# Second attention of a four-part transformer pipeline: probabilities as the stationary operand, tokens on partitions, and a new order of work in each block

### What does this kernel compute?

```python
x = x + attention0(layernorm(x), ctx)     # 16 heads of 64
x = x + moe_ffn(layernorm(x))             # top 2 of 8 experts, and a shared one
x = x + attention1(layernorm(x), ctx)     # the stage that is changed
x = x + ffn_fp8(layernorm(x))             # one scale over all tokens

def attention1(query, ctx):               # query (4, 1024, 256), ctx (4, 77, 192)
    Qp = query @ Wq + bq                  # Wq (256, 256)
    K = l2norm(ctx @ Wk + bk)
    V = ctx @ Wv + bv
    Q = l2norm(Qp)                        # then all three split into 16 heads of 16
    attn = softmax(einsum('bhqd,bhkd->bhqk', Q, K) * 16 ** -0.5)
    out = einsum('bhqk,bhkd->bhqd', attn, V)    # heads joined again: (4, 1024, 256)
    y = out @ Wo + bo + Qp
    return (y - mean(y)) / sqrt(var(y) + 1e-5) * gamma + beta
```

### What does the change do?

The product with the values is turned round. The probabilities of a chunk (keys on partitions, 128 tokens at a time) become stationary, and the values with a column for the sum of each head (17 columns a head) move, only those of the two or three heads that have rows in this chunk. The output has tokens on partitions and 8 heads of 17 columns for each 128 tokens, in four banks of `acc` in place of three. VectorE takes the reciprocal of the 16 x 8 sums per half and two token groups, and multiplies with a broadcast into `unit`; TensorE transposes `unit` back (`pe_turn_units`), and ScalarE copies it to `oT`. The reciprocal over 512 columns, the spreading products, the divisions and `act_raw` are gone, and the value tiles `va` and `vb` with them. The work of every engine within a block stands in a new order; the query's second transposition goes to the bank `proj`, at the last chunk.

```diff
+HEAD_COLS = DH3 + 1
+HEADS_OF = [range(c * P // KEYS, min(HH, -(-(c + 1) * P // KEYS))) for c in range(C3)]
+HEADS_AT = [sum(len(hs) for hs in HEADS_OF[:c]) for c in range(C3 + 1)]
+UNIT_COLS = HH * HEAD_COLS
+LATER_ROWS = 3
...
         k1T = [sb(f"k1T_{i}", [P, DC, CK], F32R) for i in range(2)]
-        va = sb("va", [P, B, DC, A_LAST + 1, A_COLS], F32)
-        vb = sb("vb", [P, B, DC, B_CHUNKS, B_COLS], F32)
+        vz = sb("vz3", [P, B, DC, HEADS_AT[C3], HEAD_COLS], F32)
         bo1, gamma = (sb(n, [P, D], F32) for n in ("bo1", "gamma"))
         bq1 = g["bq1"]
         beta = g["consts"][:, CONST_COLS:CONST_COLS + D]
...
-            return ((wide, score[0], score[1]), (acc[0], acc[1], acc[2]))[a][i]
-
         def tokens(a):
 
             return slice(2 * a * P, 2 * (a + 1) * P)
 
-        def pe_spread_last(pe, i, a):
-            at, rows = slice(SUM_AT[i], SUM_AT[i] + SUM_COLS[i]), SUM_ROWS[i]
-            pe.wait_ge(s["oinv_ready"], LAST + 1 + a)
-            if a == 0 and i == 0:
-                pe.wait_ge(s["oT_ready"], 3 * LAST)
-            if a == 1:
-                pe.wait_ge(s["acc_out"], 3 * LAST + i + 1)
-            pe.matmul(last_spread(i, a)[0:rows, tokens(a)], g["spread_sum"][i][at, :], oinv[at, tokens(a)], start=True, stop=True).then_inc(s["wide_mm"], 1)
+        def pe_turn_units(pe, n, f):
+            pe.wait_ge(s["unit_ready"], 2 * (DC * n + f) + 2)
+            for j in range(TJ):
+                last = pe.transpose(acc[2 * f][:, j * P:(j + 1) * P], unit[f][:, j, :], g["ident"][:, :])
+            last.then_inc(s["unit_mm"], 1)
+
+        def pe_turn_units_last(pe, a):
+            pe.wait_ge(s["unit_ready"], 2 * (DC * LAST + 1) + a + 1)
+            for j in (2 * a, 2 * a + 1):
+                last = pe.transpose(acc[2 + a][:, j * P:(j + 1) * P], unit[1][:, j, :], g["ident"][:, :])
+            last.then_inc(s["unit_mm"], 1)
 
         def pe_scores(pe, n, c):
             f, cc, rows = chunk(c)
...
 
         def pe_values(pe, n, c):
             f, cc, rows = chunk(c)
-            b = n // BPB
+            b, hs, at = n // BPB, HEADS_OF[cc], HEADS_AT[cc]
             pe.wait_ge(s["exp_done"], NC3 * n + c + 1)
             if c == 0 and n % BPB == 0:
                 pe.wait_ge(s["vab_out"], C3 * (b + 1))
-            p = prob[slot(n, c)][0:rows, :]
-            if cc <= A_LAST:
-                if cc == 0 and n:
-                    pe.wait_ge(s["acc_out"], 3 * (n - 1) + f + 1)
-                last = pe.matmul(acc[f][0:A_COLS, :], va[0:rows, b, f, cc, :], p, start=(cc == 0), stop=(cc == A_LAST))
-            if cc >= B_FIRST:
-                if f == 0 and cc == B_FIRST and n:
-                    pe.wait_ge(s["acc_out"], 3 * n)
-                last = pe.matmul(acc[DC][0:B_COLS, :], vb[0:rows, b, f, cc - B_FIRST, :], p, start=(f == 0 and cc == B_FIRST),
-                                 stop=(c == NC3 - 1))
+            if n == 0 and c == C3:
+                pe.wait_ge(s["vab_out"], len(SPREAD))
+            if n and cc == 0:
+                pe.wait_ge(s["oT_ready"], DC * (n - 1) + f + 1)
+            values = vz[0:rows, b, f, at:at + len(hs), :].rearrange("k h d -> k (h d)")
+            for j in range(TJ):
+                col = j % 2 * D
+                last = pe.matmul(acc[2 * f + j // 2][:, col + hs.start * HEAD_COLS:col + hs.stop * HEAD_COLS], prob[slot(n, c)][0:rows, j * P:(j + 1) * P],
+                                 values, start=(cc == 0 and j % 2 == 0), stop=(cc == C3 - 1), skip_group_check=True)
             last.then_inc(s["pv_mm"], 1)
 
         def pe_first_block(pe, c):
...
                     continue
                 if n < LAST and c in (0, 1):
                     pe_queries(pe, n + 1, c)
-                if n > 0 and c in (2, 3, 4):
-                    pe_spread(pe, n - 1, c - 2)
-                if n < LAST and c in (4, 5):
-                    pe_transpose_q(pe, n + 1, c - 4)
-                if n > 0 and c in (5, 6):
-                    pe_outputs(pe, n - 1, c - 5)
+                if c == 2:
+                    pe_turn_units(pe, n - 1, 1)
+                if c in (4, 6):
+                    pe_outputs(pe, n - 1, c // 2 - 2)
+                if n < LAST and c == 5:
+                    pe_transpose_q(pe, n + 1, 0)
+                if c == 7:
+                    pe_turn_units(pe, n, 0)
                 if n + 1 < LAST and c in (7, 8):
                     pe_transpose_x(pe, n + 2, c - 7)
+                if n < LAST and c == 9:
+                    pe_transpose_q(pe, n + 1, 1)
 
...
                 act.wait_ge(s["pv_mm"], NC3 * n + c - PROB_BUFFERS + 1)
             act.activation(prob[slot(n, c)][0:rows, :], score[c % 2][0:rows, :], ACT.Exp, scale=DH3 ** -0.5).then_inc(s["exp_done"], 1)
 
-        def act_raw(act, n, i):
-            rows, sums = SUM_ROWS[i], SUM_COLS[i]
-            act.wait_ge(s["pv_mm"], NC3 * n + ACC_AT[i] + 1)
+        def act_turned(act, n, f):
+            act.wait_ge(s["unit_mm"], DC * n + f + 1)
             if n:
-                act.wait_ge(s["oT_ready"], 3 * (n - 1) + i + 1)
-            act.activation(g["osum"][SUM_AT[i]:SUM_AT[i] + sums, :], acc[i][rows:rows + sums, :], ACT.Copy).then_inc(s["sums_out"], 1)
-            act.activation(oraw[i][0:rows, :], acc[i][0:rows, :], ACT.Copy).then_inc(s["acc_out"], 1)
+                act.wait_ge(s["proj_mm"], proj_count(n - 1, 1, 1))
+            act.activation(oT[:, f, :], acc[2 * f][:, :], ACT.Copy).then_inc(s["oT_ready"], 1)
+
+        def act_turned_last(act, a):
+            act.wait_ge(s["unit_mm"], DC * LAST + 2 + a)
+            act.activation(oT[:, 1, tokens(a)], acc[2 + a][:, tokens(a)], ACT.Copy).then_inc(s["oT_ready"], 1)
...
-                    act_raw(act, 0, 1)
+                    act_turned(act, 0, 0)
                 if c in (8, 9):
                     act_split(act, 2, 0, c - 8, xnT)
 
         def act_block(act, n):
             for c in range(NC3):
-                if n > 0 and c == 0:
-                    act_raw(act, n - 1, 2)
                 if c + 1 < NC3:
                     act_exp(act, n, c + 1)
                 elif n < LAST:
                     act_exp(act, n + 1, 0)
+                if c == 3:
+                    act_turned(act, n - 1, 1)
+                if n > 2 and c in (0, 3):
+                    act_last_norm(act, n - 3, c // 3)
                 if n < LAST and c in (1, 2):
                     act_squares(act, n + 1, c - 1)
-                if n < LAST and c == 3:
+                if n < LAST and c == 4:
                     act_unit_queries(act, n + 1)
-                if n > 2 and c in (1, 3):
-                    act_last_norm(act, n - 3, c // 2)
-                if c == 4:
-                    act_raw(act, n, 0)
-                if n < LAST and c in (4, 5):
-                    act_split(act, n + 1, 1, c - 4, qT[(n + 1) % 2])
-                if n + 1 < LAST and c == 5:
+                if n < LAST and c == 5:
+                    act_split(act, n + 1, 1, 0, qT[(n + 1) % 2])
+                if n + 1 < LAST and c == 6:
                     act_normalize(act, n + 2, 0)
                     act_normalize(act, n + 2, 1)
-                if c == 8:
-                    act_raw(act, n, 1)
+                if c == 7:
+                    act_turned(act, n, 0)
                 if n + 1 < LAST and c in (7, 8):
                     act_split(act, n + 2, 0, c - 7, xnT)
+                if n < LAST and c == 9:
+                    act_split(act, n + 1, 1, 1, qT[(n + 1) % 2])
 
...
-        def dve_inverse_sums(dve, n):
-            dve.wait_ge(s["sums_out"], 3 * (n + 1))
-            dve.reciprocal(oinv[0:SUM_END, :], g["osum"][0:SUM_END, :]).then_inc(s["oinv_ready"], 1)
-
-        def dve_inverse_sums_last(dve, a):
+        def dve_inverse(dve, n, f, a):
             if a == 0:
-                dve.wait_ge(s["sums_out"], 3 * (LAST + 1))
-            dve.reciprocal(oinv[0:SUM_END, tokens(a)], g["osum"][0:SUM_END, tokens(a)]).then_inc(s["oinv_ready"], 1)
...
-        def dve_divide(dve, n, i):
-            dve.wait_ge(s["wide_mm"], 3 * n + i + 1)
-            dve.wait_ge(s["acc_out"], 3 * n + i + 1)
-            if n:
-                dve.wait_ge(s["proj_mm"], proj_count(n - 1, 1, 1))
...
-            if i < DC:
-                last = dve.tensor_tensor(oT[0:A_ROWS, i, :], wide[0:A_ROWS, :], oraw[i][0:A_ROWS, :], ALU.mult)
-            else:
-                for f in range(DC):
-                    r = slice(f * HB * DH3, (f + 1) * HB * DH3)
-                    last = dve.tensor_tensor(oT[A_ROWS:P, f, :], wide[r, :], oraw[i][r, :], ALU.mult)
-            last.then_inc(s["oT_ready"], 1)
+                dve.wait_ge(s["pv_mm"], NC3 * n + C3 * (f + 1))
+            dve.reciprocal(unit_inv[:, f, 2 * a:2 * a + 2, :], unit_heads(f, a)[:, :, :, DH3]).then_inc(s["inv_ready"], 1)
+
+        def dve_unit(dve, n, f, a):
+            dve.wait_ge(s["inv_ready"], 2 * (DC * n + f) + a + 1)
+            if n and a == 0:
```

(157 more changed lines are left out.)

61 lines of the change are left out of this document (16 added, 45 removed).

### What does the profiler show before the change?

One profiled execution on the slowest core, in us unless ns is written; L12 is line 12 of the kernel. 1 busy time (PEld: TensorE's weight loads), 2 busy tenths in 40 slices (PEclk: granted clock), 3 DMA queues, 4 the chain that ended last, 5 costly groups with the idle time before them and its releaser, 6 DMA issues. The chain is left out here.

```text
span 977.3 us, 17919 instructions
## 1 busy us (share of the span) xinstructions
PE 899.7 (92%) x5526; PEld 754.6 (77%) x5526; DVE 765.7 (78%) x1841; ACT 545.2 (56%) x1487; POOL 364.7 (37%) x414
## 2 busy tenths in 40 slices
PE   6899999999999999999799898988999999999535
PEld 6899999999999988998798898976655555554224
DVE  7789788788879878887477676876578988867988
ACT  5667567567566654544344444454646555654377
POOL 3243334334324337666302014147456454311330
PEclk9999999999999999999999999997999999999758
DMA  9899970000100023432234344341111011000004
GB/s 310 280 313 311 326 225 0 0 0 0 33 0 2 1 75 115 128 116 103 78 120 137 121 145 138 119 125 44 44 33 49 12 39 43 1 1 1 0 3 170
DMA packets 52760, 91.84 MB, mean 94 GB/s; under 512 B 5351, under 2 KB 27600, under 8 KB 52688
## 3 DMA queue, kind: packets, MB, share of 16 engines
q1 hardware_dynamic: 46544, 74.16, 24.3%
q0 software_dynamic: 6144, 16.79, 5.3%
HBM read 34.56 MB, written 56.36 MB: 93 GB/s over the span
## 5 line engine op out<-in xcount | busy, mean ns | idle before, releaser
L527 POOL TENSOR_TENSOR prob<-prob,row_inv 128x462 f32<-128x462 f32 (+1 forms) x96 | 83.8, 875 | 178.8 <-DVE row_inv L703 178.7
L890 PE MATMUL acc<-u,probT 128*128 128x256 f32 (+1 forms) x960 | 134.2, 289 | 1.0 <-DVE u L715 1.0
L587 ACT ACTIVATE prob<-score,neg_max 128x77 f32<-128x77 f32 x512 | 121.2, 352 | 13.2 <-DVE neg_max L697 12.7
L843 PE MATMUL score<-m,xnT 128*128 128x462 f32 (+1 forms) x576 | 122.6, 350 | 0.0
L890 PEld LDWEIGHTS acc<-u,probT 128*128 128x128 f32 (+1 forms) x960 | 119.5, 189 | 1.9 <-DVE u L715 1.4
L843 PEld LDWEIGHTS score<-m,xnT 128*128 128x128 f32 x576 | 96.3, 188 | 5.8
L1227 PE MATMUL py<-w1T,hidT 128*128 x426 | 93.4, 355 | 0.0
L577 ACT ACTIVATE probT<-tr 128x512 fp32r<-128x512 f32 (+1 forms) x96 | 52.0, 545 | 66.2 <-PE tr L829 65.8
L1575 POOL DMA_INDIRECT dispatched<-xn,slots x64 | 69.2, 1081 | 43.8 <-DVEq L1360 26.5
L2051 PE MATMUL score<-qT,kbd 128*128 128x512 f32 (+1 forms) x240 | 79.3, 441 | 0.2 <-ACT prob L2152 0.2
L1227 PEld LDWEIGHTS py<-w1T,hidT 128*128 128x128 f32 x426 | 72.3, 192 | 0.1
(11 more groups left out here) (412 smaller groups left out, 2189.3 us busy)
## 6 DMA issues: line engine op xcount, KB each, us to landing
dispatched<-zeros SPq DMA_DIRECT2D x1, 33664.0 KB, 113.7
xn<-dispatched SPq DMA_DIRECT2D x71, 128.0 KB, 2.1
dispatched<-hid SPq DMA_DIRECT2D x71, 128.0 KB, 1.8
out<-x_res SPq DMA_DIRECT2D x7, 512.0 KB, 2.7
x_res<-in_x SPq DMA_DIRECT2D x1, 3072.0 KB, 16.7
consts<-in_L_ffn_W SPq DMA_DIRECT2D x8, 384.0 KB, 3.4
consts<-in_L_ffn_Ws SPq DMA_DIRECT2D x3, 384.0 KB, 3.9
x_res<-in_x SPq DMA_DIRECT2D x2, 512.0 KB, 9.0
```

The source lines that it names most:

```text
L527: gp.tensor_tensor(pr, pr, row_inv[t % 2][:, heads(k)].unsqueeze(2).to_broadcast([P, BANK_HEADS[k], KEYS]), ALU.mult).then_inc(prob_ready, 1)
L587: last = act.activation(prob[t % 2][:, h * KEYS:(h + 1) * KEYS], score_of(t, k)[:, n * KEYS:(n + 1) * KEYS], ACT.Exp, bias=neg_max[t % 2][ ...
L843: last = pe.matmul(score_of(t, k)[:, 0:BANK_HEADS[k] * KEYS], xnT[blk][i][:, dc, j * P:(j + 1) * P], m[w][:, dc, cols(k)], start=(n == 0 a ...
L890: last = pe.matmul(acc[t % 2][:, 0:D], probT[t % 2][i][0:rows, c, :], u[k][0:rows, c, :], start=(c == 0 and q == 0), stop=(c == KCH - 1 an ...
```

### How fast was the old version?

| What | Before |
|---|---|
| median of 3 runs | 982.31 us |
| the profiled execution: its time, its span | 979.25 us, 977.3 us |
| TensorE (PE) busy over the span | 899.7 us, 92% |
| VectorE (DVE) busy | 765.7 us, 78% |
| ScalarE (ACT) busy | 545.2 us, 56% |
| GpSimd (POOL) busy | 364.7 us, 37% |
| values product L2064, stretch 664 to 900 us: instructions, mean | 122, 592 ns |
| sums' reciprocal L2314 (DVE), the same stretch | 7, 3349 ns |
| division L2343 and L2347 (DVE), the same stretch | 14 each, 684 and 685 ns |
| copies of sums and raw outputs L2159 and L2160 (ACT), 512 columns | 589 to 595 ns each |
| query bias L2299, 128x512 out of an accumulator (DVE) | 14, 663 ns |

### What happened to the run time?

New time over old: 0.9593, so faster.

The changed kernel takes 941.81 us, the median of 10 runs (936.41 to 946.09), against 982.35 us for the kernel before on the same chips (10 runs): a ratio of 0.9593, with a 95% interval of 0.9565 to 0.9620. That is 40.5 us less. The forecast was 953 us, 941 to 968; the measured time is inside it by 0.8 us.

What follows compares the result with a forecast made beforehand. The prediction took TensorE to bound the changed stage: 26 us from seven blocks, 1 from the first and 4 at the end sum to 31 us saved, less possible new waits; it said 953 us, range 941 to 968.

Steps and rivals of the forecast that it cites:

- TensorE bounds the stage: In the changed stage TensorE is busy 29.79 of 30.00 us, VectorE 26.62 and ScalarE 18.11; TensorE stays the bound after.
- a product with few moving columns costs its weight load: Turned value products: 80 instructions a block, 128 stationary and 34 or 51 moving columns, at 0.11 us each, 8.8 us.
- the gate's products: Two gate products with 16 and 8 moving columns start every 0.22 us, 0.11 us each; the source of the price.
- The strongest way to a slower kernel: Value instructions cost 0.22 us each, 17.6 us a block, giving about 1020 us; slower by over 0.5% had chance 0.07.
- The saving of a block: On TensorE 13.4 us removed less 9.7 added saves 3.7 us a block; seven blocks give 26 us.
- new waits might eat up to 1 us a block: Closer coupling of VectorE's units with the next block may eat some of the saving, up to 1 us a block.
- The first block and the end: First block, without spreading products, gives 1 us; at the end 6 us shrink to about 2, giving 4 us.
- VectorE's share: VectorE loses a 3.35 us reciprocal and 2.7 us of divisions, gains about 2.5 us, and falls to about 23 us.

### Why was the prediction right, and where it fell short?

The forecast said faster, 953 us, and the kernel takes 941.8 us. The main cause: TensorE is full in the blocks, and its work in a block fell from 30.0 to 25.15 us, 4.9 us each, because the three spreading products went (3.05 us) and the turned value product is cheaper (10.98 to 8.66 us, less 0.86 us for transposing the result back); and the new order of work lets nearly all of it through. With the turned product under the old order the kernel took 959.0 us, so about 23 of the 40 us came that way and the order brought the other 17 (15 by the ratios). The direction and the mechanism were forecast; the size was not. The forecast added up 31 us where 40.5 came, and the range held the result by 0.8 us only, less than the scatter of the runs (936.4 to 946.1 us), so that it held is partly luck.

- **That TensorE bounds the stage** held. Freeing VectorE alone in the kernel before, by a reciprocal over 32 columns, took its busy time from 26.62 to 23.93 us in 30 and left the kernel at 981.0 us against 980.8. After the change TensorE is still busy 29.91 of 30 us.
- **That a product with few moving columns costs its weight load** held. It was priced at 0.11 us an instruction from the gate's products and measured 0.10: eight take 0.80 us with 51 columns and 0.81 us with 34, and padded to 96 columns still 0.81 us, with the kernel at 943.4 us. With one stationary column and 72 moving, six products of the second stage start 0.03 us apart, so the price is the 128 stationary columns'. The strongest way to a slower kernel, twice that price, did not happen. The Trainium skill, in "TensorE: Matmul & The Clock Gate", section "LDWEIGHTS (loading the stationary operand)", puts a load at its columns over 1.2 in ns; for 128 columns that is an estimate of 107 ns. The spacing in the trace, 100 to 102 ns, is 4 to 6% below it.
- **The saving of a block was too small**: 3.7 us forecast, 4.9 measured, and over seven blocks that is 8 of the 11 us missing. About 0.6 us is the price (8.2 us instead of 8.8). Another 0.65 us stand behind the old value products, which the forecast counted as 10.3 us of pure work though their spacing adds up to 10.98: on balance mostly 0.09 us ahead of each spreading product and 0.2 and 0.3 us ahead of two of the transposes, the same in all five blocks. Whether those are waits or what the next product costs is not shown. 0.4 us are shorter query projection and transposes. Against these three stand 0.4 us of new waits. Nearly 2 us more of the 11 are what the forecast left out of its own sum (982 - 31 = 951, and it said 953).
- **That new waits might eat up to 1 us a block** held: they eat about 0.4 us, inside the value products' 8.66 us, just ahead of the query projections. The largest on TensorE from 730 to 820 us is one of 1.0 us, for the query bias on VectorE. Under the old order it would have been too little: there a block took 28.25 us, 3.1 more than 25.15.
- **The order's worth was missed.** The forecast took 13.4 us off TensorE, added 9.7 and passed the difference on whole, "since TensorE is full", and credited the order with nothing. Two runs show that the old order would not have passed it on. Without the spreading products alone, the kernel before lost 10 us, where 7 x 3.05 = 21 were freed: TensorE then stood 8.8 us from 700 to 850 us for the split of the queries on VectorE. With the turned product in the old order, TensorE stood for 6.6 us more than in the new order in those 150 us, and a further 8.4 us (an estimate from the granted clock) went to a lower clock. So a full TensorE was not reason enough for the step. It came true because of the new lists, whose part the forecast did not argue.
- **A lower clock** had no place in the forecast. What it costs is told by the old order: TensorE was busy 2.94 of 4 us (it waited 0.81 us for an exponential that stood behind the unit queries on ScalarE), and then the granted clock fell from 1.00 to 0.50, from 2.4 to 1.2 GHz, for over 6 us. The same wait stood ahead of all three falls of that trace. Blocks without one took 26.0 and 26.1 us, with one 28.8 to 30.2. But standing alone does not settle it: in the new order with only the queries' way put back, six waits of 1.4 us were followed by one fall, and in the old order with only the queries' way moved TensorE stood 9.2 of 150 us and the clock stayed at 1.00. What decides is not shown. In the kernel after, the clock is 1.00 from 2.3 us into the first block to the end of the last.
- **The first block and the end** were sized well. From the first scores to the next block's first query projection the first block went from 35.05 to 33.75 us, 1.3 us where 1 was forecast; about 0.5 us of it is the clock, which was still at 0.50 for the first 3.4 us before and 2.3 us after. What follows the last value product went from 69.4 to 65.4 us, 4.0 us where 4 was forecast.
- **VectorE's share** was sized well too: four reciprocals at 218 ns and four products at 419 ns are 2.5 us, as forecast.

The profiled execution gained only 35.8 us, since its third stage began 3.4 us later than before's. In the traces of all eight kernels that start lies between 669.6 and 677.8 us; why is not shown. The medians of the runs are the measure.

### What carries over to other kernels?

When an engine is full, removing work from it pays in full only if the lists of the other engines can run at the new pace: look for the engine and the wait that stood just behind it, and move those items in the lists together with the cut. A float32 product whose stationary side is 128 columns cost about 0.10 us an instruction with 34, 51 and 96 columns moving, and one with 512 moving 0.43 us. So compare the instructions times their price: here 24 at 0.43 us, 10.3 us a block, against 80 at 0.10, 8.2 us; columns up to 96 came for nothing. A wait of about 1 us on TensorE can cost more than itself, since the clock can go with it: three such waits in one kernel cost it about 8 us of clock, while in another five of six of 1.4 us cost only themselves.

### What did the runs show of the hardware that was not expected?

- Eight value instructions take 0.80 to 0.81 us with 34, 51 or 96 columns moving. The moving columns don't set it in this range; the stationary ones do: six products with one stationary column and 72 moving start 0.03 us apart.
- A stretch of 4 us with 1.06 us of standing was followed by a granted clock of 0.50 for more than 6 us in the kernel with the turned product in the old order. In the new order with the queries' way put back, 4 us with 1.44 us of standing (716 to 720) were followed by 0.50 for 3.4 us, and 4 us with 1.62 (771 to 775) by no fall. In the kernel after, a stretch of 3 us with 0.65 us of standing (part of a wait of 1.0 us that began before it) was followed by no fall either. Its windows are

```profile
783.00:787.00 4.00, 3.54 (x27) 3.20 (x26) 4.00 (x12) 1.58 (x3) 3.56 (x3) 1.00 0.00 0
787.00:790.00 3.00, 2.35 (x17) 2.19 (x18) 2.79 (x7) 1.40 (x5) 2.36 (x3) 1.00 0.39 101
790.00:795.00 5.00, 5.00 (x39) 4.66 (x38) 3.52 (x13) 4.89 (x14) 4.04 (x6) 1.00 0.17 49
```

- The busy share of TensorE doesn't tell what its time went to: at 29.79 of 30 us before, value products with two instructions at 0.43 us each had spacings of 0.95 us ahead of a spreading product and of 1.07 and 1.18 us ahead of two transposes, 0.65 us a block on balance. A profile models the ends of matmuls, so a short gap can hide in the busy time; the spacing of starts shows it.
